# Cross attention of a decoder layer: heads in groups of four, fewer projection and turning banks, all streams written out

## The chip, the cores and the metric

The kernel runs on one core of a Trainium2 chip. The metric is the device time of one launch in microseconds (us). The core has five instruction streams that meet only at semaphores: TensorE (PE; PEld is its weight loads), VectorE (DVE), ScalarE (ACT), GpSimd (POOL) and SyncE (SP, which issues the transfers). TensorE writes its results to PSUM, eight banks of 512 fp32 columns on 128 partitions; ScalarE and VectorE read them from there.

## The reference

A decoder layer in three parts on x of 32 x 112 x 256: a causal linear attention with an MLP, a cross attention to a context of 32 x 375 x 256, and a mixture of experts, each with a normalised residual. The change is in the cross attention, whose core is

```
xn = layer_norm(x, norm_w, norm_b)
cn = layer_norm(context, ctx_norm_w, ctx_norm_b)
q = (xn @ Wq).reshape(b, n, HEADS, DIM_HEAD)
k, v = halves of cn @ Wkv
sim = jnp.einsum('bhid,bhjd->bhij', q * scale, k)
attn = jax.nn.softmax(where(context_mask, sim, neg), axis=-1)
out = jnp.einsum('bhij,bhjd->bhid', attn, v)
return out @ Wo
```

with 16 heads of 64, 112 queries and 375 keys in each of the 32 batches.

## The kernel before, in words

The three parts run one after the other (`layer1`, `layer2`, `layer3`); the change is in `layer2` alone. Every fp32 factor of a product is split into two fp16 halves, hi and lo, and a product is three matmuls (hi x hi, lo x hi, hi x lo). After a matmul group ScalarE therefore reads the bank into the high half and VectorE reads it again for the low half; only then is the bank free.

The stage works batch by batch. A batch has 16 steps s, one for each head, and the order of every engine is written out by hand in its `body(b, par)`. While head s of batch b is attended, step s also computes one of the 16 projection pieces of batch b + 1 (`PIECES`, line 820: six v pieces of 512 columns, eight k pieces of 375, two q pieces of 448) and at some steps prepares batch b + 2.

TensorE in step s (lines 1047 to 1066):

1. `turn_scores(b, s)` (1012): waits for the normalised probabilities of head s and transposes them in three pieces into one of two turning banks `t_ps[h % 2]`. It also waits until the low half of head s - 2, the last reader of that bank, is done (`pt_lo_done`).
2. `piece(b + 1, ..., s)` (967): claims the next of three projection banks `pb`, that is, waits until its user three uses before has been read, then six matmuls (v, k) or 24 (q).
3. At even s `scores` for heads s + 4 and s + 5 (1000), two heads on two halves of the array's rows, into the two score banks `s_ps[0..1]`, and `values` for heads s - 2 and s - 1 (1019), two heads on two halves of its columns, into `o_ps`. `scores` waits until `mask_max` of head s + 3 is done, `values` until the low half of head s - 1 is.
4. At s = 3 `out_rows(b - 1)` (1037), 24 matmuls of 256 columns into a projection bank (W). At s = 9 and 11 `turn_ctx` (960, C0 and C1), at s = 13 and 14 `turn_x` (955, X0 and X1): transposes of the normalised context and x of batch b + 2, each into a projection bank.

ScalarE in step s (1142 to 1161): at s = 1 and 9 `out_high` (1130), then `softmax_exp` of head s + 2 (1119), `turned_high(s)` (1125: pt_hi), `piece_high` of piece s (1104), and at s = 10, 12 the columns of C0, C1 (1097), at s = 14, 15 those of X0, X1 (1089), which free these banks.

VectorE in step s (1270 to 1304): at s = 1 and 9 `out_low` (1243), then `piece_low` of piece s - 1 (1207), which frees that piece's bank, `turned_low(s)` (1238: pt_lo), a reciprocal for head s + 2, `mask_max` of head s + 4 (1225), and at some steps a part of a layer norm: the residual at 4 (1248), statistics at 0, 1, 2 and 4 (1185), moments at 5, `norm_out` at 10, `prep_x` at 11 (1200).

POOL in step s (1396): `normalise` of head s + 2 (1391), and the masks, rstd, context rows and splits of the batches to come. SP (926) loads context and mask of each batch, 64 transfers, two batches ahead.

`pt_hi` and `pt_lo` hold four heads each (806); `turned_high(h)` waits until the values of head h - 4 are done. The uses of the projection banks are counted in the order in which TensorE makes them (`body_uses`, 836; `claim`, 951; `freed`, 881). A batch in the middle has 21 uses (16 pieces, W, two C, two X), a multiple of three, and so ScalarE, VectorE, POOL and SP run batches 2 to 29 in a loop over pairs of batches (`batches`, 914), with batch numbers and semaphore counts from registers; TensorE's stream is already written out for all 32.

```
NPB = 3
pb = [psum(f"b_pb{i}", [P, 512]) for i in range(NPB)]
s_ps = [psum(f"b_s{i}", [P, 512]) for i in range(2)]
t_ps = [psum(f"b_t{i}", [P, 512]) for i in range(2)]
o_ps = psum("b_o", [P, 512])
```

Of the kernel before, what the change touches and what calls it, by code (L numbers as in the profile page):

```python
# [757 lines left out]
def layer2(nc, a, x_sb, ident, half_neg, passed, sb_in, psum_in, sem):  # L758
# [6 lines left out]
    with stack:  # L765
# [40 lines left out]
        pt_hi, pt_lo = (sb(f"pt_{n}", [JP, 4, JT * T], F16) for n in ("hi", "lo"))  # L806
# [27 lines left out]
        PRE = (turns(0) + [("P", 0, s) for s in range(PREP_AT)] + turns(1) + [("P", 0, s) for s in range(PREP_AT, NCH)])  # L834

        def body_uses(b):

            uses = []
            for s in range(H):
                if not is_last(b):  # L840
                    uses.append(("P", s))
                if s == W_AT and not is_first(b):
                    uses.append(("W", 0))
                if has_prep(b):
                    uses += [(kind, at.index(s)) for kind, at in (("X", X_AT), ("C", C_AT)) if s in at]
            if is_last(b):
                uses.append(("W", 1))
            return uses

        def is_first(b):  # L850
            return isinstance(b, int) and b == 0

        def is_last(b):
            return isinstance(b, int) and b == B - 1

        def has_prep(b):
            return not isinstance(b, int) or b + 2 < B

        PER = len(body_uses(None))
        assert PER % NPB == 0  # L860

        def use_in(b, item):

            less = 0 if is_first(b) else PER - len(body_uses(0))
            if is_last(b):
                less += PER - len(body_uses(B - 2))
            return b, len(PRE) - less + body_uses(b).index(item)

        def use_piece(n, s):
            return (0, PRE.index(("P", 0, s))) if is_first(n) else use_in(n - 1, ("P", s))  # L870

        def use_turn(n, kind, k):
            return (0, PRE.index((kind, n, k))) if isinstance(n, int) and n < 2 else use_in(n - 2, (kind, k))

        def use_out(b):
            return use_in(b, ("W", 1)) if is_last(b) else use_in(b + 1, ("W", 0))

        def ready(use):
            return use[0] * PER + use[1] + 1

        def freed(use):
            return use[0] * (PER // NPB) + use[1] // NPB + 1

        def bank(use):
            return pb[use[1] % NPB]

        def free_of(use):
            return pb_free[use[1] % NPB]
# [22 lines left out]
        def x_row(b):  # L911
            return x_sb[:, bass.ds(b, 1), :].rearrange("p a d -> p (a d)")
# [14 lines left out]
        def _(sp):  # L927
            def load(n, par):
                settle(sp, passed, (xc_done, n - 1))
                sp.dma_start(ctx[:, par, :, :], a["ctx_1024"][bass.ds(n, 1), :, :].rearrange(  # L930
                    "a (p t) d -> p (a t) d", t=JT)).then_inc(ctx_loaded[par], 16)
                settle(sp, passed, (mask_done, n - 1))
                sp.dma_start(mask8[:, par, :], a["mask_BxS2_bf1"][bass.ds(n, 1), :].rearrange(
                    "a s -> (a s)").partition_broadcast(T)).then_inc(mask_loaded[par], 16)
# [10 lines left out]
            with sp.Fori(1, B // 2) as i:  # L945
                for par in range(2):
                    load(2 * i + par, par)

        @block.tensor
        def _(pe):  # L950
            def claim(use):
                at_least(pe, pb_free[use[1] % NPB], freed(use) - 1)
# [38 lines left out]
            def written(n, *pieces):  # L991

                last = {}
                for s in sorted(PIECES.index(piece) for piece in pieces):
                    use = use_piece(n, s)
                    last[use[1] % NPB] = use
# [3 lines left out]
            def scores(b, par, h):  # L1000

                written(b, ("q", h // 8), ("k", h // 2))
                at_least(pe, s_masked, H * b + h)
                for n, (q2, k2) in enumerate(((q2_hi, k2_hi), (q2_lo, k2_hi), (q2_hi, k2_lo))):
                    for r in range(2):
                        rows = slice(DH * r, DH * (r + 1))
                        mm = pe.matmul(s_ps[r][0:T, 0:S2], q2[rows, par, h // 2, :], k2[rows, par, h // 2, 0:S2],  # L1007
                                       start=(n == 0), stop=(n == 2))
                        if n == 2:
                            mm.then_inc(s_ready, 1)  # L1010

            def turn_scores(b, h):
                pe.wait_ge(p_norm_done, H * b + h + 1)
                at_least(pe, pt_lo_done, H * b + h - 1)
                for t in range(JT):
                    mm = pe.transpose(t_ps[h % 2][0:JP, t * T:(t + 1) * T], p_norm[:, h % 4, t * JP:(t + 1) * JP], ident[0:T, 0:T])  # L1016
                mm.then_inc(t_ready, 1)

            def values(b, par, h):
# [6 lines left out]
                c = (h // 2 % 4) * T  # L1026
                for t in range(JT):
                    keys = slice(t * T, (t + 1) * T)
                    for n, (v2, pt) in enumerate(((v2_hi, pt_hi), (v2_hi, pt_lo), (v2_lo, pt_hi))):
                        last = t == JT - 1 and n == 2  # L1030
                        for r in range(2):
                            mm = pe.matmul(o_ps[DH * r:DH * (r + 1), c:c + T], v2[:, par, t, (h + r) * DH:(h + r + 1) * DH],  # L1032
                                           pt[:, (h + r) % 4, keys], start=(t == 0 and n == 0), stop=last)
                            if last:
                                mm.then_inc(av_done, 1)
# [11 lines left out]
            def body(b, par):  # L1047
                for s in range(H):
# [3 lines left out]
                    if s % 2 == 0 and s + AHEAD < H:  # L1052
                        scores(b, par, s + AHEAD)
                    elif s % 2 == 0 and not is_last(b):
                        scores(b + 1, 1 - par, s + AHEAD - H)
                    if s % 2 == 0 and s >= 2:
                        values(b, par, s - 2)
                    elif s == 0 and not is_first(b):
                        values(b - 1, 1 - par, H - 2)
# [21 lines left out]
            for h in range(0, AHEAD, 2):  # L1081
                scores(0, 0, h)
            for b in range(B):
                body(b, b % 2)
            values(B - 1, 1, H - 2)
# [3 lines left out]
        def _(act):  # L1089
# [90 lines left out]
            batches(act, body)  # L1180
# [3 lines left out]
        def _(dve):  # L1184
            def prep_stats(n, par, tiles):
                dve.wait_ge(ctx_loaded[par], 16 * (half_of(n) + 1))
# [20 lines left out]
            def piece_low(n, par, s):  # L1207
# [15 lines left out]
                ins.then_inc(pb_free[use[1] % NPB], 1)  # L1223

            def mask_max(b, par, h):
# [5 lines left out]
                dve.tensor_tensor_reduce(s_neg[:, h % 2, :], s_ps[h % 2][0:T, 0:S2], mask_bias[:, par, :], -1.0, 3.4e38,  # L1231
# [6 lines left out]
            def turned_low(b, h):  # L1238
                dve.wait_ge(pt_hi_done, H * b + h + 1)
                dve.tensor_tensor(pt_lo[:, h % 4, :], t_ps[h % 2][0:JP, 0:JT * T], pt_hi[:, h % 4, :],  # L1240
# [65 lines left out]
            def half_of(n):  # L1306

                return n // 2 if isinstance(n, int) else halves[0]

            halves = [None]  # L1310
# [18 lines left out]
            body(0, 0)  # L1329
# [759 lines left out]
```

## Time and profile before

| | |
|---|---|
| median of 3 runs | 2374.93 us (2368.71 to 2377.71) |
| the profiled execution's own time | 2368.95 us |
| its span, first to last instruction | 2367.0 us |
| mean granted TensorE clock | 0.964 |
| busy share of the span: PE, DVE, ACT, POOL | 94%, 66%, 59%, 31% |
| cross attention: first to last turn of probabilities | 821.2 to 2038.9 us |

The window of one batch says which engine has no time left; the timelines of single engines say how long a step takes and what ended the idle time before it. TensorE's matmuls overlap, so the distance from one start to the next is what one costs, not its duration; the same holds for ScalarE and VectorE, where an instruction begins about 0.1 us before the one ahead of it is shown as ended. "x2" or "x3" is a run of like instructions shown as one line.

### The profile page before, as it was taken

The page shows a single profiled execution, that of the slowest core. Times are in us where ns is not written, and L with a number is a line of the kernel's source. Part 1 is how long each engine was busy: PE and PEld are TensorE (multiplying, and loading weights), DVE is VectorE, ACT ScalarE, POOL GpSimd, SP SyncE. Part 2 cuts the span into 40 slices and gives each one's busy share as a digit, 9 for nine tenths or more (in the row PEclk, how much of TensorE's full clock was granted, in tenths as well). Part 3 has the DMA queues.
Part 4 walks back from the last instruction along what each step waited for, and adds up shares of the span by engine and source line. Part 5 has one row for each costly group of instructions (what it writes and reads, how often), then busy time and mean ns, then how long its engine had stood idle before and what let it go on. Part 6 is the DMA issues. An engine that isn't in the chain of part 4 may idle for free. (4 is left out here: it accounts for less than half of the span.)

```text
span 2367.0 us, 60858 instructions
## 1 busy us (share of the span) xinstructions
PE 2215.9 (94%) x20706; PEld 1659.8 (70%) x20706; DVE 1552.4 (66%) x4402; ACT 1385.2 (59%) x3136; POOL 744.0 (31%) x1303
## 2 busy tenths in 40 slices
PE   5999999999996599999999999999999999779998
PEld 4776876876875367776767677777767676668886
DVE  4545545545544478777777777787777777466657
ACT  5556446446441467677676767676776767444444
POOL 1121221211211344444454544444444544100003
PEclk8999999999998799999999999999999999659999
DMA  5100000000000300000000000000000000212302
GB/s 137 36 2 1 0 0 0 0 0 0 0 1 1 100 11 14 15 9 15 9 15 10 15 9 15 12 13 15 9 15 9 15 2 2 73 22 87 106 1 63
DMA packets 45672, 50.94 MB, mean 22 GB/s; under 512 B 19120, under 2 KB 37664, under 8 KB 45504
## 3 DMA queue, kind: packets, MB, share of 16 engines
q1 hardware_dynamic: 45504, 48.45, 6.9%
q8 instruction: 136, 2.23, 0.4%
q14 instruction: 32, 0.26, 0.0%
HBM read 44.78 MB, written 3.67 MB: 20 GB/s over the span
## 5 line engine op out<-in xcount | busy, mean ns | idle before, releaser
L1393 POOL TENSOR_SCALAR p_norm<-p,p_rec 112x375 f32<-112x375 f32 x512 | 303.2, 593 | 638.2 <-DVE p_rec L1236 575.1
L1240 DVE TENSOR_TENSOR pt_lo<-b_t,pt_hi 125x336 f16<-125x336 f32 x512 | 258.0, 504 | 149.0 <-ACT pt_hi L1128 143.9
L1231 DVE CUSTOM_DVE_ANT_0 s_neg<-b_s,mask_bias 112x375 f32<-112x375 f32 x512 | 274.8, 537 | 94.0 <-PE b_s L1007 89.3
L1128 ACT ACTIVATE pt_hi<-b_t 125x336 f16<-125x336 f32 x512 | 227.3, 444 | 145.1 <-PE b_t L1016 141.3
L1122 ACT ACTIVATE p<-s_neg,neg_max 112x375 f32<-112x375 f32 x512 | 308.1, 602 | 1.3 <-DVE neg_max L1231 1.3
L1016 PE MATMUL b_t<-ident,p_norm 112*125 112x112 f32 x1536 | 274.6, 289 | 10.7 <-POOL p_norm L1393 5.4
L1016 PEld LDWEIGHTS b_t<-ident,p_norm 112*125 112x125 f32 x1536 | 216.1, 191 | 51.8 <-POOL p_norm L1393 28.9
L646 POOL TENSOR_SCALAR_AFFINE_SELECT sm<-sm 112x448 f32<-112x448 f32 x128 | 71.5, 581 | 433.1 <-ACT sm L430 433.1
L1116 ACT ACTIVATE v_hi<-b_pb 125x512 f16<-125x512 f32 x192 | 114.8, 598 | 111.3 <-PE b_pb L64 111.1
L62 PE MATMUL b_pb<-cn_hi,b_wk_hi 128*128 128x375 f16 x512 | 165.9, 324 | 1.9 <-DVE b_wk_lo L1267 1.9
L64 PE MATMUL b_pb<-cn_hi,b_wk_lo 128*128 128x375 f16 x512 | 165.1, 322 | 0.0
L63 PE MATMUL b_pb<-cn_lo,b_wk_hi 128*128 128x375 f16 x512 | 164.9, 322 | 0.0
L1113 ACT ACTIVATE k_hi<-b_pb 128x375 f16<-128x375 f32 x256 | 124.2, 485 | 61.3 <-PE b_pb L64 56.7
L430 ACT ACTIVATE sm<-a_s 112x448 f32<-112x448 f32 x128 | 62.5, 540 | 163.2 <-PE a_s L299 163.2
L62 PE MATMUL b_pb<-b_wv_hi,cn_hi 128*125 128x512 f16 x384 | 147.6, 384 | 5.3 <-issue 3.8
L64 PE MATMUL b_pb<-b_wv_hi,cn_lo 128*125 128x512 f16 x384 | 147.2, 383 | 0.0
L63 PE MATMUL b_pb<-b_wv_lo,cn_hi 128*125 128x512 f16 x384 | 147.0, 383 | 0.0
L1221 DVE SCALAR_TENSOR_TENSOR v_lo<-b_pb,v_hi 125x512 f16<-125x512 f32 x192 | 131.0, 682 | 18.2 <-ACT v_hi L1116 18.2
L1032 PE MATMUL b_o<-pt_hi,v_hi 125*64 125x112 f16 x1536 | 139.0, 223 | 1.8 <-DVE pt_lo L1240 1.8
L1216 DVE SCALAR_TENSOR_TENSOR k_lo<-b_pb,k_hi 128x375 f16<-128x375 f32 x256 | 138.3, 541 | 2.0 <-ACT k_hi L1113 2.0
L1032 PEld LDWEIGHTS b_o<-pt_hi,v_hi 125*64 125x64 f16 x1536 | 87.2, 110 | 73.0 <-issue 43.5
L1032 PE MATMUL b_o<-pt_lo,v_hi 125*64 125x112 f16 x1536 | 133.0, 215 | 0.0
(246 smaller groups left out, 6460.4 us busy)
## 6 DMA issues: line engine op xcount, KB each, us to landing
w_raw<-in_L_ffn_W_dram SPq DMA_DIRECT2D x16, 1024.0 KB, 7.4
ctx<-in_ctx_dram SPq DMA_DIRECT2D x32, 375.0 KB
out_dram<-c_z SPq DMA_DIRECT2D x8, 448.0 KB, 3.2
x_sb<-in_x_dram SPq DMA_DIRECT2D x1, 3136.0 KB, 19.1
ff<-in_L_attn_w_dram SPq DMA_DIRECT2D x2, 1024.0 KB, 7.1
b_stage<-in_L_xattn_Wkv_dram SPq DMA_DIRECT2D x2, 1024.0 KB, 10.0
mask<-in_mask_BxS_bf_dram SPq DMA_DIRECT2D x32, 41.0 KB, 2.6
a_raw<-in_L_attn_wq_dram SPq DMA_DIRECT2D x1, 1024.0 KB, 5.0
```

Source lines behind the costliest of these rows:

```text
L62: pe.matmul(out, lh, rh, start=first, stop=False)
L63: pe.matmul(out, lh, rl, start=False, stop=False)
L64: return pe.matmul(out, ll, rh, start=False, stop=last)
L1016: mm = pe.transpose(t_ps[h % 2][0:JP, t * T:(t + 1) * T], p_norm[:, h % 4, t * JP:(t + 1) * JP], ident[0:T, 0:T])
L1032: mm = pe.matmul(o_ps[DH * r:DH * (r + 1), c:c + T], v2[:, par, t, (h + r) * DH:(h + r + 1) * DH], pt[:, (h + r) % 4, keys], start=(t == 0 ...
L1122: act.activation(p32[:, h % 4, :], s_neg[:, h % 2, :], ACT.Exp, bias=neg_max[:, h % 4:h % 4 + 1], scale=-1.0, accum_out=p_sum[:, h % 4:h % ...
L1128: act.activation(pt_hi[:, h % 4, :], t_ps[h % 2][0:JP, 0:JT * T], ACT.Identity).then_inc(pt_hi_done, 1)
L1216: ins = dve.scalar_tensor_tensor(k2_lo[:, par, j, 0:S2], ps[:, 0:S2], UNSCALE, k2_hi[:, par, j, 0:S2], ALU.mult, ALU.subtract)
L1221: ins = dve.scalar_tensor_tensor(v2_lo[:, par, t, cols], ps[0:JP, :], UNSCALE, v2_hi[:, par, t, cols], ALU.mult, ALU.subtract)
L1231: dve.tensor_tensor_reduce(s_neg[:, h % 2, :], s_ps[h % 2][0:T, 0:S2], mask_bias[:, par, :], -1.0, 3.4e38, ALU.add, ALU.min, neg_max[:, h ...
L1240: dve.tensor_tensor(pt_lo[:, h % 4, :], t_ps[h % 2][0:JP, 0:JT * T], pt_hi[:, h % 4, :], ALU.subtract).then_inc(pt_lo_done, 1)
L1393: pool.tensor_scalar(p_norm[:, h % 4, :], p32[:, h % 4, :], p_rec[:, h % 4:h % 4 + 1], 0.0, ALU.mult, ALU.add).then_inc(p_norm_done, 1)
```

## The change

- `scores` and `values` run at every fourth step, for four heads: at s = 0, 4, 8 and 12 the scores of heads s + 4 to s + 7, as two pairs one after the other, into four score banks, then the values of heads s - 4 to s - 1, again pair after pair.
- The eight banks are divided anew: four score banks (two before), two projection banks (three), one turning bank (two), one for the values.
- `turn_scores(h)` waits for the low half of head h - 1, the last reader of the one turning bank.
- `pt_hi` and `pt_lo` hold eight heads; `turned_high(h)` waits for the values of head h - 8.
- A use of a projection bank waits for the use two before it. The 21 uses of a batch are no multiple of two, so the uses are numbered through in one list, and ScalarE, VectorE, POOL and SP are written out for all 32 batches, without loops and registers.

```
-        pt_hi, pt_lo = (sb(f"pt_{n}", [JP, 4, JT * T], F16) for n in ("hi", "lo"))
+        NPT = 8
+        pt_hi, pt_lo = (sb(f"pt_{n}", [JP, NPT, JT * T], F16) for n in ("hi", "lo"))
...
-        NPB = 3
+        NPB = 2
         pb = [psum(f"b_pb{i}", [P, 512]) for i in range(NPB)]
-        s_ps = [psum(f"b_s{i}", [P, 512]) for i in range(2)]
-        t_ps = [psum(f"b_t{i}", [P, 512]) for i in range(2)]
+        QUAD = 4
+        s_ps = [psum(f"b_s{i}", [P, 512]) for i in range(QUAD)]
+        t_ps = psum("b_t", [P, 512])
         o_ps = psum("b_o", [P, 512])
...
+        USES = turns(0) + [("P", 0, s) for s in range(PREP_AT)] + turns(1) + [("P", 0, s) for s in range(PREP_AT, NCH)]
+        for b in range(B):
+            USES += body_uses(b)
+        use_number = {use: i for i, use in enumerate(USES)}
...
         def freed(use):
-            return use[0] * (PER // NPB) + use[1] // NPB + 1
+            return use // NPB + 1
...
-        def batches(eng, body):
-
-            body(0, 0)
-            body(1, 1)
-            with eng.Fori(1, B // 2 - 1) as i:
-                for par in range(2):
-                    body(2 * i + par, par)
-            body(B - 2, 0)
-            body(B - 1, 1)
+        def batches(body):
+            for b in range(B):
+                body(b, b % 2)
...
             def scores(b, par, h):
 
-                written(b, ("q", h // 8), ("k", h // 2))
+                written(b, ("q", h // 8), ("k", h // 2), ("k", h // 2 + 1))
                 at_least(pe, s_masked, H * b + h)
...
+                for m in range(2):
+                    for n, (q2, k2) in enumerate(((q2_hi, k2_hi), (q2_lo, k2_hi), (q2_hi, k2_lo))):
+                        for r in range(2):
+                            rows = slice(DH * r, DH * (r + 1))
+                            mm = pe.matmul(s_ps[2 * m + r][0:T, 0:S2], q2[rows, par, h // 2 + m, :], k2[rows, par, h // 2 + m, 0:S2],
+                                           start=(n == 0), stop=(n == 2))
...
             def turn_scores(b, h):
                 pe.wait_ge(p_norm_done, H * b + h + 1)
-                at_least(pe, pt_lo_done, H * b + h - 1)
+                at_least(pe, pt_lo_done, H * b + h)
...
             def values(b, par, h):
...
-                pe.wait_ge(pt_lo_done, H * b + h + 2)
+                pe.wait_ge(pt_lo_done, H * b + h + QUAD)
...
+                for first in range(h, h + QUAD, 2):
+                    c = (first // 2 % 4) * T
...
-                    if s % 2 == 0 and s + AHEAD < H:
+                    if s % QUAD == 0 and s + AHEAD < H:
                         scores(b, par, s + AHEAD)
...
-                    if s % 2 == 0 and s >= 2:
-                        values(b, par, s - 2)
+                    if s % QUAD == 0 and s >= QUAD:
+                        values(b, par, s - QUAD)
...
             def turned_high(b, h):
                 act.wait_ge(t_ready, H * b + h + 1)
-                at_least(act, av_done, H * b + h - 3)
-                act.activation(pt_hi[:, h % 4, :], t_ps[h % 2][0:JP, 0:JT * T], ACT.Identity).then_inc(pt_hi_done, 1)
+                at_least(act, av_done, H * b + h + 1 - NPT)
+                act.activation(pt_hi[:, h % NPT, :], t_ps[0:JP, 0:JT * T], ACT.Identity).then_inc(pt_hi_done, 1)
```

## Rows read from the trace of the kernel before

**Rows 1.** Windows, one batch. PE, PEld, DVE, ACT, POOL busy (count); PEclk, DMA share, GB/s.

```profile
941.20:979.40 38.20, 37.71 (x405) 27.10 (x405) 29.64 (x96) 26.73 (x70) 17.86 (x33) 1.00 0.05 14
```

**Rows 2.** Tile b_t: duration min/median/max in ns, first and last start in us.

```profile
L1016 PE MATMUL b_t<-ident,p_norm x1536: 260/273/552, 821.2 to 2038.9; 112*125 112x112 f32 x192
```

**Rows 3.** Timeline of TensorE, step 10: start us, duration us, what, count.

```profile
1500.44 0.32 PE L64 MATMUL b_pb<-cn_hi,b_wk_lo 128*128 128x375 f16 x1
1500.70 0.37 PE L1007 MATMUL b_s<-k_hi,q_hi 64*112 64x375 f16 x2
...
1501.06 0.32 PE L1007 MATMUL b_s<-k_lo,q_hi 64*112 64x375 f16 x2
1501.31 0.24 PE L1032 MATMUL b_o<-pt_hi,v_hi 125*64 125x112 f16 x2
...
1501.73 0.21 PE L1032 MATMUL b_o<-pt_hi,v_lo 125*64 125x112 f16 x2
1501.87 0.58 PE L1016 MATMUL b_t<-ident,p_norm 112*125 112x112 f32 x3
1502.29 0.38 PE L62 MATMUL b_pb<-b_wv_hi,cn_hi 128*125 128x512 f16 x1
```

**Rows 4.** Timeline of TensorE: turns and pieces of steps 4, 6, 7 and 9.

```profile
1485.32 0.48 PE L1016 MATMUL b_t<-ident,p_norm 112*125 112x112 f32 x3
1485.64 0.38 PE L62 MATMUL b_pb<-b_wv_hi,cn_hi 128*125 128x512 f16 x1
...
1488.62 0.33 PE L62 MATMUL b_pb<-cn_hi,b_wk_hi 128*128 128x375 f16 x1
...
1489.58 0.48 PE L1016 MATMUL b_t<-ident,p_norm 112*125 112x112 f32 x3
...
1497.63 0.58 PE L1016 MATMUL b_t<-ident,p_norm 112*125 112x112 f32 x3
```

**Rows 5.** Timeline of ScalarE, steps 4 to 14: high halves, exp, C and X columns.

```profile
1485.84 0.45 ACT L1128 ACTIVATE pt_hi<-b_t 125x336 f16<-125x336 f32 x1 [1.81 <-PE b_t L1016]
...
1489.78 0.48 ACT L1113 ACTIVATE k_hi<-b_pb 128x375 f16<-128x375 f32 x1 [0.51 <-PE b_pb L64]
1490.16 0.60 ACT L1122 ACTIVATE p<-s_neg,neg_max 112x375 f32<-112x375 f32 x1
...
1490.75 0.44 ACT L1128 ACTIVATE pt_hi<-b_t 125x336 f16<-125x336 f32 x1
...
1501.18 0.66 ACT L1101 ACTIVATE cn<-b_pb,b_bc,b_gc 128x375 f32<-128x375 f32 x1
...
1509.75 0.60 ACT L1116 ACTIVATE v_hi<-b_pb 125x512 f16<-125x512 f32 x1 [0.31 <-PE b_pb L64]
1510.24 0.44 ACT L1094 ACTIVATE xt<-b_pb,b_bx,b_gx 128x112 f32<-128x112 f32 x1
```

**Rows 6.** Timeline of VectorE, steps 2 to 11: low halves, mask_max, prep_x.

```profile
1481.75 0.54 DVE L1216 SCALAR_TENSOR_TENSOR k_lo<-b_pb,k_hi 128x375 f16<-128x375 f32 x1
1482.20 0.51 DVE L1240 TENSOR_TENSOR pt_lo<-b_t,pt_hi 125x336 f16<-125x336 f32 x1
...
1482.69 0.53 DVE L1231 CUSTOM_DVE_ANT_0 s_neg<-b_s,mask_bias 112x375 f32<-112x375 f32 x1
1483.15 0.08 DVE L1231 DVE_READ_ACCUMULATOR2_ANT neg_max<- 112x1 f32 x1
...
1486.32 0.51 DVE L1240 TENSOR_TENSOR pt_lo<-b_t,pt_hi 125x336 f16<-125x336 f32 x1 [2.22 <-ACT pt_hi L1128]
...
1499.37 0.50 DVE L1240 TENSOR_TENSOR pt_lo<-b_t,pt_hi 125x336 f16<-125x336 f32 x1
...
1503.92 0.67 DVE L1204 TENSOR_SCALAR xn<-x_sb,b_mom,b_rstd 112x256 f32 x1
```

**Rows 7.** Timeline of TensorE, early in the stage: a piece after an idle time.

```profile
856.10 0.43 PE L62 MATMUL b_pb<-b_wv_hi,cn_hi 128*125 128x512 f16 x1 [1.47 <-DVE k_lo L1216]
```

**Rows 8.** Windows, the stretch behind that piece, columns as in rows 1.

```profile
857.10:860.20 3.10, 3.10 (x28) 1.56 (x27) 1.67 (x6) 1.52 (x4) 2.11 (x4) 0.50 0.00 0
```

More of the change, by code:

```diff
@@ L840, in body_uses @@
                 if not is_last(b):
[L841 removed]
+                    uses.append(("P", b + 1, s))
                 if s == W_AT and not is_first(b):
[L843 removed]
+                    uses.append(("W", b - 1, 0))
                 if has_prep(b):
[L845 removed]
+                    uses += [(kind, b + 2, at.index(s)) for kind, at in (("X", X_AT), ("C", C_AT)) if s in at]
@@ L846, in body_uses @@
             if is_last(b):
-                uses.append(("W", 1))
+                uses.append(("W", b, 0))
             return uses
         def is_first(b):
-            return isinstance(b, int) and b == 0
+            return b == 0
         def is_last(b):
-            return isinstance(b, int) and b == B - 1
+            return b == B - 1
         def has_prep(b):
[L857 to L867, printed above, removed]
+            return b + 2 < B
@@ L944, in _ @@
                     load(1, 1)
-            with sp.Fori(1, B // 2) as i:
-                for par in range(2):
-                    load(2 * i + par, par)
+            for n in range(2, B):
+                load(n, n % 2)
         @block.tensor
@@ L951, in claim @@
             def claim(use):
-                at_least(pe, pb_free[use[1] % NPB], freed(use) - 1)
+                at_least(pe, free_of(use), freed(use) - 1)
                 return bank(use)
@@ L995, in written @@
                     use = use_piece(n, s)
-                    last[use[1] % NPB] = use
+                    last[use % NPB] = use
                 for use in last.values():
@@ L1022, in values @@
                     written(b, *(("v", j) for j in range(2 * JT)))
-                pe.wait_ge(pt_lo_done, H * b + h + 2)
+                pe.wait_ge(pt_lo_done, H * b + h + QUAD)
                 if h % 8 == 0:
                     at_least(pe, o_lo_done, 2 * b + h // 8)
[L1026 to L1035, printed above, removed]
+                for first in range(h, h + QUAD, 2):
+                    c = (first // 2 % 4) * T
+                    for t in range(JT):
+                        keys = slice(t * T, (t + 1) * T)
+                        for n, (v2, pt) in enumerate(((v2_hi, pt_hi), (v2_hi, pt_lo), (v2_lo, pt_hi))):
+                            last = t == JT - 1 and n == 2
+                            for r in range(2):
+                                i = first + r
+                                mm = pe.matmul(o_ps[DH * r:DH * (r + 1), c:c + T], v2[:, par, t, i * DH:(i + 1) * DH],
+                                               pt[:, i % NPT, keys], start=(t == 0 and n == 0), stop=last)
+                                if last:
+                                    mm.then_inc(av_done, 1)
             def out_rows(b):
@@ L1080, in _ @@
                 piece(0, 0, s)
-            for h in range(0, AHEAD, 2):
+            for h in range(0, AHEAD, QUAD):
                 scores(0, 0, h)
-            for b in range(B):
-                body(b, b % 2)
-            values(B - 1, 1, H - 2)
+            batches(body)
+            values(B - 1, 1, H - QUAD)
             out_rows(B - 1)
@@ L1179, in _ @@
                 softmax_exp(0, h)
-            batches(act, body)
+            batches(body)
             out_high(B - 1, 1)
@@ L1239, in turned_low @@
                 dve.wait_ge(pt_hi_done, H * b + h + 1)
-                dve.tensor_tensor(pt_lo[:, h % 4, :], t_ps[h % 2][0:JP, 0:JT * T], pt_hi[:, h % 4, :],
+                dve.tensor_tensor(pt_lo[:, h % NPT, :], t_ps[0:JP, 0:JT * T], pt_hi[:, h % NPT, :],
                                   ALU.subtract).then_inc(pt_lo_done, 1)
@@ L1328, in _ @@
                 sum_reciprocal(0, h)
-            body(0, 0)
-            body(1, 1)
-            with dve.Fori(1, B // 2 - 1) as i:
-                halves[0] = i + 1
-                for par in range(2):
-                    body(2 * i + par, par)
-            body(B - 2, 0)
-            body(B - 1, 1)
+            batches(body)
             out_low(B - 1, 1)
@@ L1429, in _ @@
                 normalise(0, h)
-            body(0, 0)
-            body(1, 1)
-            with pool.Fori(1, B // 2 - 1) as i:
-                halves[0], halves[1] = i + 1, i
-                for par in range(2):
-                    par_of[0] = 1 - par
-                    body(2 * i + par, par)
-            body(B - 2, 0)
-            body(B - 1, 1)
+            batches(body)
             residual_rstd(B - 1)
```

52 lines of the change are left out of this document (19 added, 33 removed).

## The prediction

> **What bounds the kernel now.** I first cut the cross attention by windows of one batch: TensorE is busy 37.71 of 38.20 us at the full clock of 2.4 GHz, VectorE 29.64, ScalarE 26.73, and the DMA engines 0.05 of the time [rows 1]. The turns of the probabilities run from 821.2 to 2038.9 us, 1217.7 us for 32 batches, or 38.05 each [rows 2]. So this stage is half of the span and TensorE's own work sets it; about 0.5 us a batch is waiting. Second, the timeline of TensorE through an even step shows what the change aims at: the group of scores and values, which uses half tiles of the array, has gaps where it begins, in its middle and where it ends [rows 3]. Third, the timelines of ScalarE and VectorE give the time that a bank takes to come free, because the change takes one projection bank and one turning bank away [rows 4 to 6].
>
> **What it gives: fewer switches.** The last projection matmul starts at 1500.44 and would end its 0.16 turn at 1500.60; the next piece starts at 1502.29. Less the turn's 0.32 (1485.32 to 1485.64 [rows 4]) the group costs 1.37 us. Its matmuls alone, at the cadence inside it, are 3 pairs of 0.16 and 9 of 0.05 (1501.31 to 1501.73 for 8), 0.95 together. So entering, changing and leaving cost 0.42 [rows 3]. A group of four heads does the same work with one such price for two: 0.42 saved four times a batch, 1.7 us, or 54 us over 32 batches. No row shows a group of four; the saving lies between 0 and this, and I take all of it, since inside the group the cadence stays even from one key tile to the next. The Trainium skill (TensorEngine Tiling, Key Properties) says that a change of tiling mode drains the array, and TensorE: Matmul & The Clock Gate (Step-by-step) puts a drain at about 128 cycles: three drains would be 0.16 us a group and 20 us in all, an estimate. The measured 0.42 decides.
>
> **What the one turning bank costs.** turn_scores(h) must now wait for pt_lo(h-1), the VectorE read of the only bank, and the piece, scores and values of that step stand behind it on TensorE. From a turn's start pt_hi can begin after 0.52 [rows 4, 5], pt_lo 0.48 later [rows 5, 6], and lasts 0.50; with 0.05 for the semaphore (an estimate) the bank is free 1.03 after pt_hi begins, 1.55 after the turn at best. A step without scores has 0.32 of turn and 0.96 of k piece (1488.62 to 1489.58), 1.30 for a v piece (by its 512 columns for 375), 1.2 for a q piece (24 at 0.05). On ScalarE k_hi begins 0.20 after its piece, holds the engine 0.38, and exp 0.59 more before pt_hi [rows 5]; so pt_hi is late by the piece before it.
>
> **What the two projection banks cost.** A use waits for the use two before it, and a piece's bank is free only after its low half. On VectorE this stands behind pt_lo of the step, reciprocal and mask_max: 0.49 and 0.46, so 0.95 after pt_lo begins, then about 0.55 for k, 0.72 for v [rows 6]. Between plain steps the wait for pt_lo covers this. It doesn't where a C or X turn stands between two pieces: there the next piece takes the bank of the piece just done.
>
> **A batch worked through.** I start at the turn of step 4, after the long output projection, with all engines caught up. A group of four lasts 1.27 (1500.60 to the turn at 1501.87) and another 0.95, 2.2 us, and the turn behind it 0.42 in place of 0.32 [rows 3]. Waits of TensorE, in us:
> - Steps 4 to 8. The turn of 4 at 0, group to 3.80, turn 5. Before turn 6: pt_lo(5) at 4.90, k2 done at 5.18, wait 0.27. Before 7: k_hi, exp, pt_hi at 6.35, so 7.38 against 6.96, 0.42. Before 8: 9.22 against 8.99, 0.23.
> - Steps 8 to 12. Turn 9 at 13.02. The output's read stands ahead there, so pt_lo(9) is 1.74 after the turn as now [rows 4, 6]; C0 waits 0.47 for v3's low half and turn 10 another 0.12. k4 wants k3's bank: its low half begins at 14.76+0.95, free at 16.31, 0.69. v4 wants C0's bank, which ScalarE reads (0.66) behind k4's high half: 0.20+0.38+0.66+0.05 after k4, less the turn, 0.98.
> - Steps 12 to 0. k5 wants v4's bank, whose low half stands behind prep_x (0.67): 1.31. Before turn 14 0.15; v5 for k6's bank 0.69. X1 wants X0's bank, read by ScalarE (0.44) only behind v5's high half (0.49): 1.18. Before turn 0 0.28; v0 for X1's bank 0.48.
> - Steps 0 to 4. Turn 2, by the same 1.74+0.55 after turn 1: 0.91. Turn 3: 0.46. The output projection of step 3 lets all catch up.
>
> Sums: 0.92, 2.26, 4.09 and 1.37, so 8.6 us of waits. The present 0.5 goes into them. A batch becomes 38.05 - 1.7 - 0.5 + 8.6, 6.4 us longer. Of 32 batches 30 (0 to 29) hold the C and X turns: 192 us. Batch 30 has pieces but no such turns, batch 31 no pieces, and the 16 pieces ahead of the loop go through two banks: some 4 us for the three. Other parts of the kernel don't change. The profiled execution took 2368.95 us, 1.95 of it outside its span of 2367.0, 0.25% under the median of 2374.93. With 196 us more I predict **2565 us**.
>
> **What costs nothing.** Eight turned tiles in place of four only move a wait of ScalarE back; four score banks let VectorE take four heads without waiting for TensorE between, and TensorE's wait for mask_max is as now, for the head before. Values wait for pt_lo of the step before, which the turn has just waited for. The written-out streams issue the same instructions and the same 64 loads in the same order on SP; POOL keeps its order, two steps ahead of the turns. Their code is longer, and the DMA engines that bring it are idle 0.95 of the time [rows 1]. The trace shows no loop's end as a wait; I take 0, with 10 us either way, inside the range. If this cover were gone, an engine that fetches late would delay pt_hi or pt_lo, now on TensorE's path.
>
> **Rivals.**
> (a) *The clock falls too.* Where a piece waited 1.47 us for a bank at 856 us, the granted clock was 0.50, 1.2 GHz, from 857.1 to 860.2 [rows 7, 8], so 1.55 us of work was lost. My waits come in pairs of about 1 us round C0 to k5 and v5 to X1. One such fall a batch is 31 times 1.55, 48 us: 2613; two make 2661. Against: each wait is shorter than 1.47. The Trainium skill (TensorE: Matmul & The Clock Gate, A second HAM failure mode) tells that cycling through PSUM banks with small idle times makes the clock swing between its levels. That trace agrees with it for one wait, at a start with three banks.
> (b) *Only the turning bank waits*, the piece banks being free sooner than I placed them. Of my waits those before turns sum to 2.84; 2.84 - 1.7 - 0.5 is 0.6 a batch: 2388. Against: the order on ScalarE (high half, then X or C) is fixed in the code, and so is the low half behind mask_max.
> (c) *Other side: TensorE stays the bound* and the 54 us come: 2315. It needs the bank of the turn to be free within the 1.28 us of turn and k piece. It decides there: the rows give 1.55 at best, and 8 of 16 pieces are k. For it speaks only that VectorE has 8.6 us of idle time a batch.
> (d) *The grouping doesn't do what it says*: each pair inside the four pays the price again. Then 54 us are missing: 2619.
>
> **How the numbers follow.** Forecast 0.66; (a) 0.12, (b) 0.10, (c) 0.07, (d) 0.05. My waits rest on in-order queues and on durations that repeat within hundredths; a third of them too many or too few is 2.9 us a batch, 86 us. The range 2470 to 2640 takes this, (d) and one clock fall a batch; (b), (c) and two falls lie outside, 0.2. A difference under 0.5%, 12 us, can hardly be told from no change here. (b) lies near that: 0.03 for same; faster 0.06, slower 0.91.
>
> **What would show it.** In the profile after: TensorE's share in a batch's window near 36 of 44.5 us; idle time before the turns ended by pt_lo, before pieces by k_lo, v_lo and by ScalarE's cn and xt; a wait of about 1.2 us before the second X turn; entering and leaving gaps four times a batch. Wrong if a batch takes under 40 us, if the piece matmuls show no wait for low halves, or if the clock leaves 1.00 in the middle of the stage.

## The result, and the profile after

The changed kernel takes 2597.89 us (median of 4 runs, 2590.72 to 2599.37) against 2374.6 beside it (2368.71 to 2377.71): a ratio of 1.0945, 95% interval 1.0914 to 1.0977. It is slower by 223 us; 2565 was predicted, with a range of 2470 to 2640.

The first view is again a window of one batch, in the middle of the stage, with the columns of [rows 1]:

```profile
1244.54:1289.69 45.15, 38.66 (x405) 27.19 (x406) 30.19 (x95) 26.82 (x71) 17.85 (x32) 1.00 0.04 11
```

Against [rows 1] the batch takes 45.15 us in place of 38.20. TensorE is busy for 38.66 of them, so 6.5 us of it stand still where 0.5 did, and the clock is granted in full. No other engine has become busy: VectorE is at 30.19, ScalarE at 26.82. Where every engine has idle time, a chain that goes from one engine to the next sets the pace; the rows below show it.

The turns answer to [rows 2]:

```profile
L1003 PE MATMUL b_t<-ident,p_norm x1536: 261/273/550, 833.3 to 2268.0; 112*125 112x112 f32 x192
```

From the first to the last turn there are 1434.7 us where there were 1217.7: 217 of the 230 us by which the profiled execution is longer (2599.37 against 2368.95 of its own time). The first turn starts 12 us later, but that is the execution and not the change: in an experiment below that goes through the same two banks it starts at 822.3, and in one with three at 829.6.

A group of four heads, on TensorE's timeline, answers to [rows 3]:

```profile
1501.57 0.32 PE L64 MATMUL b_pb<-cn_hi,b_wk_lo 128*128 128x375 f16 x1
1501.83 0.37 PE L994 MATMUL b_s<-k_hi,q_hi 64*112 64x375 f16 x2
1502.03 0.32 PE L994 MATMUL b_s<-k_hi,q_lo 64*112 64x375 f16 x2
1502.19 0.32 PE L994 MATMUL b_s<-k_lo,q_hi 64*112 64x375 f16 x2
1502.35 0.32 PE L994 MATMUL b_s<-k_hi,q_hi 64*112 64x375 f16 x2
...
1503.92 0.58 PE L1003 MATMUL b_t<-ident,p_norm 112*125 112x112 f32 x3
1504.34 0.32 PE L62 MATMUL b_pb<-cn_hi,b_wk_hi 128*128 128x375 f16 x1
```

The second pair of scores (1502.35) follows the first at the cadence of 0.16 and pays nothing. The piece ends at 1501.57 + 0.16, the next begins at 1504.34; less 0.32 of turn that is 2.29 us, of which six pairs at 0.16 and 18 at 0.05 are 1.86. One price of 0.43 is paid for four heads, as [rows 3] showed 0.42 for two.

The waits of TensorE, from the table of waits (us in total, times, longest):

```profile
PE b_t L1003 <- DVE pt_lo L1228: 74.7, 198, 1.7
PE b_pb L62 <- DVE v_lo L1209: 34.5, 33, 4.2
PE b_pb L944 <- ACT xt L1082: 33.4, 30, 1.1
PE b_pb L62 <- ACT cn L1089: 24.7, 31, 0.8
PE b_pb L62 <- DVE k_lo L1204: 21.8, 59, 0.4
PE b_pb L950 <- DVE v_lo L1209: 16.4, 30, 0.5
...
PE b_pb L62 <- ACT xt L1082: 7.0, 30, 0.2
```

All seven lines are waits for a bank: the first for the one turning bank, the others for one of two projection banks. They sum to 212.5 us. Where they stand in a batch is seen on the timeline, of which mainly the instructions that waited are shown; the number in brackets is the idle time before the instruction:

```profile
1523.80 0.48 PE L1003 MATMUL b_t<-ident,p_norm 112*125 112x112 f32 x3
...
1528.65 0.32 PE L63 MATMUL b_pb<-cn_lo,b_wk_hi 128*128 128x375 f16 x1
1528.81 0.32 PE L64 MATMUL b_pb<-cn_hi,b_wk_lo 128*128 128x375 f16 x1
1529.36 0.55 PE L1003 MATMUL b_t<-ident,p_norm 112*125 112x112 f32 x3 [0.22 <-DVE pt_lo L1228]
...
1531.27 0.55 PE L1003 MATMUL b_t<-ident,p_norm 112*125 112x112 f32 x3 [0.18 <-DVE pt_lo L1228]
1531.66 0.38 PE L62 MATMUL b_pb<-b_wv_hi,cn_hi 128*125 128x512 f16 x1
...
1533.28 0.55 PE L1003 MATMUL b_t<-ident,p_norm 112*125 112x112 f32 x3 [0.17 <-DVE pt_lo L1228]
...
1539.24 0.51 PE L950 MATMUL b_pb<-ident,xc 125*128 125x125 f32 x3 [0.55 <-DVE v_lo L1209]
...
1540.55 0.33 PE L62 MATMUL b_pb<-cn_hi,b_wk_hi 128*128 128x375 f16 x1 [0.35 <-DVE k_lo L1204]
...
1542.81 0.43 PE L62 MATMUL b_pb<-b_wv_hi,cn_hi 128*125 128x512 f16 x1 [0.81 <-ACT cn L1089]
...
1545.92 0.33 PE L62 MATMUL b_pb<-cn_hi,b_wk_hi 128*128 128x375 f16 x1 [0.97 <-DVE v_lo L1209]
...
1551.78 0.43 PE L62 MATMUL b_pb<-b_wv_hi,cn_hi 128*125 128x512 f16 x1 [0.39 <-DVE k_lo L1204]
...
1554.40 0.29 PE L944 MATMUL b_pb<-ident,xn 112*128 112x112 f32 x1 [1.11 <-ACT xt L1082]
...
1556.25 0.55 PE L1003 MATMUL b_t<-ident,p_norm 112*125 112x112 f32 x3 [0.22 <-DVE pt_lo L1228]
...
1563.04 0.55 PE L1003 MATMUL b_t<-ident,p_norm 112*125 112x112 f32 x3 [0.96 <-DVE pt_lo L1228]
```

The turn of step 4 is at 1523.80, that of step 8 at 1533.28, 9.48 us later. No bracket of this batch is over 1.11 us. The chain behind the first three waits is seen in two rows of VectorE's timeline:

```profile
1530.62 0.51 DVE L1228 TENSOR_TENSOR pt_lo<-b_t,pt_hi 125x336 f16<-125x336 f32 x1
...
1532.63 0.51 DVE L1228 TENSOR_TENSOR pt_lo<-b_t,pt_hi 125x336 f16<-125x336 f32 x1 [0.30 <-ACT pt_hi L1116]
```

The low halves begin at 1530.62 and 1532.63, the turns that wait for them at 1531.27 and 1533.28, both 0.65 later.

### The profile page after: what moved, and what is told of

Read it like the earlier page. It is cut to its first block and busy times, and to the rows that moved or that the text cites. A ratio compares the mean times of both kernels' runs of the same rounds, so it can differ in the third digit from the quotient of the medians.

```text
span 2597.7 us, 57772 instructions
## 1 busy us (share of the span) xinstructions
PE 2257.2 (87%) x20706; PEld 1670.3 (64%) x20706; DVE 1568.6 (60%) x4402; ACT 1389.6 (53%) x3136; POOL 742.7 (29%) x1303
## 5 line engine op out<-in xcount | busy, mean ns | idle before, releaser
L1003 PE MATMUL b_t<-ident,p_norm 112*125 112x112 f32 x1536 | 282.3, 293 | 82.2 <-DVE pt_lo L1228 74.7
L1003 PEld LDWEIGHTS b_t<-ident,p_norm 112*125 112x125 f32 x1536 | 210.2, 189 | 170.3 <-issue 129.3
L62 PE MATMUL b_pb<-cn_hi,b_wk_hi 128*128 128x375 f16 x512 | 166.8, 326 | 47.4 <-DVE v_lo L1209 34.5
L1021 PE MATMUL b_o<-pt_hi,v_hi 125*64 125x112 f16 x1536 | 127.3, 219 | 1.1 <-DVE pt_lo L1228 1.1
L1021 PE MATMUL b_o<-pt_hi,v_lo 125*64 125x112 f16 x1536 | 124.3, 215 | 0.0
L1021 PE MATMUL b_o<-pt_lo,v_hi 125*64 125x112 f16 x1536 | 124.3, 215 | 0.0
```

The source lines that it names most:

```text
L62: pe.matmul(out, lh, rh, start=first, stop=False)
L1003: mm = pe.transpose(t_ps[0:JP, t * T:(t + 1) * T], p_norm[:, h % 4, t * JP:(t + 1) * JP], ident[0:T, 0:T])
```

## The experiments

The theory after the result was that of the prediction: banks that come free late, less a saving of 1.7 us a batch. Left open were how the loss is divided between the two kinds of bank, whether grouping saves at all, and whether writing out the loops costs. In the tables a batch is the time from the first to the last turn divided by 32, as it was for [rows 2] (38.05), and a ratio is to the kernel before on the same chip, with its 95% interval.

### Giving banks back, with the grouping kept

Four kernels group by four. To have banks to spare they keep two score banks, in which the second pair of scores of a group is written over the first. They leave out, then, the scores of two heads in four; every instruction still runs, but the scores of a group are reported ready only when all four are written. The rest is the changed kernel with this diff or a part of it:

```diff
-        s_ps = [psum(f"b_s{i}", [P, 512]) for i in range(QUAD)]
+        s_ps = [psum(f"b_s{i}", [P, 512]) for i in range(2)]
-        NPB = 2
+        NPB = 3
-        t_ps = psum("b_t", [P, 512])
+        t_ps = [psum(f"b_t{i}", [P, 512]) for i in range(2)]
-                at_least(pe, pt_lo_done, H * b + h)
+                at_least(pe, pt_lo_done, H * b + h - 1)
```

**four_2p_1t**, the control (two projection banks, one turning bank):

> Control for the three runs beside it. Leaves out: of each four heads the scores of the first two are overwritten by those of the last two in the same two score banks before anything reads them, so two score banks suffice and two banks are spare; all instructions, waits and orders of the changed kernel stay, only the first score of a group is ready 0.5 us later. Banks as in the change (two projection, one turning). Theory (waits for the lost banks set the time): 2598 within 15, since the late score meets VectorE idle. Rival (it is the group of four itself that starves VectorE and ScalarE): slower still, 2615 or more, because each group's first score comes later.

**four_2p_2t**, with the second turning bank:

> As the control, with a second turning bank and nothing else changed; groups of four heads, two projection banks. Theory: the waits before turns (2.84 us of my 8.6 a batch) go, the 5.8 before pieces and C and X turns stay: 5.8 - 1.7 - 0.5 is 3.6 a batch over before, about 2480 (2450 to 2520). Rival, only the turning bank counts: 2330 or less. Rival, the grouping itself: over 2570.

**four_3p_1t**, with the third projection bank:

> As the control, with a third projection bank and nothing else changed; groups of four heads, one turning bank. Theory: the 5.8 us of waits before pieces, C and X turns go; the waits before turns stay and grow, since a wait before a piece gave ScalarE time that is now missing: 3 to 4.5 us in place of 2.84, so 0.8 to 2.3 a batch over before: 2400 to 2445. Rival, only the projection banks count: 2330 or less. Rival, the grouping itself: over 2570.

**four_3p_2t**, with both:

> As the control, with the banks of before (three projection, two turning); groups of four heads. Theory: the switches that are saved, 1.7 us a batch or 54 us, come out nearly whole, because TensorE is the bound again: 2320 to 2345. Rival, the grouping itself (steps without scores are too short for VectorE's 1.40 us a step, the fourth too long): 2375 or more even with these banks. Rival, a group of four saves no switch: 2365 to 2380, with gaps inside the group.

| kernel | us, median | ratio | batch |
|---|---|---|---|
| four_2p_1t | 2601.17 | 1.0984 (1.0919 to 1.105) | 45.18 |
| four_2p_2t | 2581.96 | 1.0868 (1.0811 to 1.0925) | 44.46 |
| four_3p_1t | 2514.65 | 1.0583 (1.052 to 1.0647) | 42.29 |
| four_3p_2t | 2392.3 | 1.0081 (1.0054 to 1.0109) | 38.50 |

The control stands for the changed kernel within 0.35 us a batch (45.18 against 44.83). The other three missed their theory, all in one direction; four_2p_2t and four_3p_2t came out where the rival "the grouping itself" had them. But four_3p_2t, 209 us under the control, shows that most of the loss is the banks'. One turning bank given back brings 0.72 us a batch, one projection bank 2.89, both together 6.68. So the losses overlap: with one of the two banks back, the other still holds TensorE. In the table of waits of four_3p_1t those before turns have grown from 74.7 to 129.1 us:

```profile
PE b_t L1003 <- DVE pt_lo L1228: 129.1, 261, 2.0
```

And with all banks there, the grouping makes the kernel 0.8% slower than before, not faster by 54 us. The table of waits of four_3p_2t shows two waits that no theory had expected there:

```profile
PE b_t L1003 <- POOL p_norm L1369: 57.0, 97, 3.8
PE b_pb L62 <- ACT xt L1082: 17.8, 30, 0.6
```

The largest of these in a batch is 0.99 us, before the turn of step 8. Three steps of four have now only a turn and a piece, some 1.3 to 1.6 us on TensorE. VectorE's timeline of four_3p_2t in these steps, of which only the low halves of turns and one reciprocal are shown:

```profile
1496.47 0.50 DVE L1228 TENSOR_TENSOR pt_lo<-b_t,pt_hi 125x336 f16<-125x336 f32 x1
...
1498.20 0.49 DVE L1228 TENSOR_TENSOR pt_lo<-b_t,pt_hi 125x336 f16<-125x336 f32 x1
1498.61 0.15 DVE L1224 RECIPROCAL p_rec<-p_sum 112x1 f32<-112x1 f32 x1
...
1499.67 0.49 DVE L1228 TENSOR_TENSOR pt_lo<-b_t,pt_hi 125x336 f16<-125x336 f32 x1
```

The low halves are 1.73 and 1.47 us apart with nothing idle between, so VectorE needs as long for such a step as TensorE or longer, and the reciprocal that GpSimd needs for a head stands behind the low halves. GpSimd itself makes the rows of the batch after next in steps 5 and 6. The normalised head comes late. At the largest wait it is GpSimd's order that counts, as its rows and the turn show:

```profile
1498.39 1.04 POOL L1331 TENSOR_TENSOR b_rstd<-b_rstd,half_neg 128x4 f32<-128x4 f32 x1
...
1500.13 0.60 POOL L1369 TENSOR_SCALAR p_norm<-p,p_rec 112x375 f32<-112x375 f32 x1
...
1500.78 0.58 PE L1003 MATMUL b_t<-ident,p_norm 112*125 112x112 f32 x3 [0.99 <-POOL p_norm L1369]
```

The reciprocal of head 8 is done at 1498.76, but GpSimd is then at the rstd of the batch after next, and normalises the head only at 1500.13. The scores that are reported late in these four kernels may have a part in such waits; how large it is wasn't tested.

### Unrolling alone, and the banks alone

**two_3p_2t** is before's grouping by two and before's banks, in the written-out form and with room for eight turned heads. Its diff to the changed kernel, in part:

```diff
-        NPB = 2
+        NPB = 3
-        QUAD = 4
...
-                    if s % QUAD == 0 and s + AHEAD < H:
+                    if s % 2 == 0 and s + AHEAD < H:
```

> Scores and values in pairs as before, three projection banks, two turning banks and two score banks as before; only the loops over the batches are written out on every engine. If writing out costs nothing, as my prediction has it (0, give or take 10 us): 2373 us, between 2363 and 2383, and a batch period of 38.3 us. Rival: writing out is itself part of the loss (more instructions to fetch on five engines); then 2385 us or more, with idle time of an engine that nothing releases.

It took 2373.63 us, ratio 0.9996 (0.9968 to 1.0024), a batch 37.99. Writing out costs nothing here, and neither does the room for eight heads.

**two_2p_1t** is the same with two projection banks and one turning bank:

> The new banks without the new grouping: scores and values in pairs at every second step, but two projection banks and one turning bank (two score banks, so two banks stay unused). My prediction charged the 8.6 us of waits per batch to the banks; if a bank's chain is what costs whatever the grouping, the time is 2374 + 30 x 8.6 = about 2630, and above 2600 at least, since no switches are saved. Rival that the first four runs suggest: the waits are so long because grouping leaves three steps in four with a turn and a piece alone, which are shorter than the bank's way through ScalarE and VectorE; with pairs every second step has 1.2 us of other work, and only the two steps of each four without it, and the steps with a turn of the inputs, wait: 3 to 5 us per batch, 2465 to 2525.

It took 2567.35 us, ratio 1.0827 (1.077 to 1.0885), a batch 43.98; this lies between the two expectations. The banks alone cost 5.99 us a batch with heads in pairs. The uneven steps make it worse, but less than the rival had it: with the banks of the change, the grouping adds 0.85 (44.83 of the changed kernel against 43.98), net of what it saves in switches. The bank waits in its table:

```profile
PE b_t L1003 <- DVE pt_lo L1228: 61.0, 72, 1.7
PE b_pb L62 <- DVE v_lo L1209: 37.0, 63, 4.2
PE b_pb L62 <- DVE k_lo L1204: 22.2, 60, 0.4
PE b_pb L62 <- ACT xt L1082: 19.9, 30, 0.7
```

The turns wait 72 times in place of 198, since every second step has scores and values that hide the bank's way; the wait before the X turn and that for cn are gone (one of 1.2 us is left), and that for xt behind the X turn has grown from 7.0 to 19.9 us.

### The order on ScalarE

**cols_first** is the changed kernel with the columns of a C or X turn ahead of the step's piece on ScalarE:

```diff
                     turned_high(b, s)
+                    if has_prep(b):
+                        if s - 1 in X_AT:
+                            x_columns(b + 2, X_AT.index(s - 1))
...
                     if not is_last(b):
                         piece_high(b + 1, 1 - par, s)
```

> The changed kernel with one thing moved: ScalarE copies the columns of a turned input (X and C) ahead of the step's piece instead of behind it. In the changed kernel the piece after such a turn waits 1.11, 0.23, 0.81 us for the bank and the X turn 1.1; theory: those banks come free 0.5 us earlier, at four places of each batch, and 1.2 to 2 us of 6.9 come back: 2540 to 2565 us. Rival: the piece's own eviction is then later by the time of the columns, and the next piece waits for that instead: 2590 to 2605, no change.

It took 2544.31 us, ratio 1.0728 (1.0683 to 1.0773), a batch 43.32: 1.5 us back. The three waits for cn and xt (24.7, 33.4 and 7.0 us) are gone from its table, and the wait for v_lo has grown from 34.5 to 65.3:

```profile
PE b_pb L62 <- DVE v_lo L1209: 65.3, 63, 4.2
```

So both theories were at work: of the 65.1 us of waits that are gone, 30.8 came back before the pieces that are now later. The order in which one engine reads the banks is a part of the price of a bank.

### Why the grouping alone does not pay

**early_norm** is four_3p_2t with the reciprocal first on VectorE and GpSimd's rows in step 4; the last statistics and the moments that these rows need go to steps 3 and 4, one earlier each, which the cut leaves out:

```diff
+                    if s + 2 < H:
+                        sum_reciprocal(b, s + 2)
...
                     if s > 0 and not is_last(b):
                         piece_low(b + 1, 1 - par, s - 1)
-                        if s == 5:
+                        if s == 4:
                             prep_rstd(b + 2)
-                        if s == 6:
                             prep_rows(b + 2, par)
```

> Grouping by four with three projection and two turning banks (as four_3p_2t, with the scores of the first two heads of each four left out in the same way), which took 2392 us; here VectorE's reciprocal of a head's sum stands first in its step instead of behind the piece's and the turn's low halves, and the moments and the normalised context rows of the batch after next are made in step 4 instead of 5 and 6. Theory: the grouping does save TensorE its 1.7 us per batch, and gives it back because in the short steps 5 to 8 the normalised head comes late (0.99 us of wait at step 8 and 0.6 more elsewhere); with the chain ahead of it shorter, 30 x 1.5 us come back: 2347 us, between 2335 and 2365. Rival: VectorE has 1.75 us of work per step against TensorE's 1.2 us in a short one, so the wait only moves to the low half of a turn or of a piece: 2380 to 2395.

It took 2479.62 us, ratio 1.0462 (1.0416 to 1.0508), a batch 41.13: a miss by both theories. On GpSimd's timeline the context rows stand ahead of the normalised heads in program order, and they wait for moments that VectorE makes late in step 4:

```profile
1510.67 0.24 POOL L1329 TENSOR_SCALAR b_rstd<-b_mom 128x4 f32<-128x4 f32 x1 [4.15 <-DVE b_mom L1185]
...
1513.00 1.62 POOL L1343 TENSOR_SCALAR xc<-ctx,b_rstd,b_shift 125x256 f32<-125x256 f32 x3 [0.24 <-POOL b_shift L1335]
1514.60 1.16 POOL L1369 TENSOR_SCALAR p_norm<-p,p_rec 112x375 f32<-112x375 f32 x2
```

On TensorE the turn of step 7 waits for that, and the clock falls behind it:

```profile
1515.24 0.58 PE L1003 MATMUL b_t<-ident,p_norm 112*125 112x112 f32 x3 [2.68 <-POOL p_norm L1369]
1515.66 0.38 PE L62 MATMUL b_pb<-b_wv_hi,cn_hi 128*125 128x512 f16 x1
...
1516.45 0.63 PE L62 MATMUL b_pb<-b_wv_hi,cn_hi 128*125 128x512 f16 x1
```

The window of that stretch, with the columns of [rows 1]:

```profile
1516.10:1519.20 3.10, 3.10 (x11) 2.02 (x10) 0.98 (x4) 1.44 (x5) 1.17 (x2) 0.51 0.32 113
```

In the same piece a matmul's time goes from 0.38 to 0.63, and over these 3.1 us the granted clock is 0.51, the level of 1.2 GHz. The mean granted clock of the execution is 0.938, where the other kernels of this case have 0.955 to 0.966. One wait of 2.68 and some 1.5 us of work lost to the clock are most of the 4.45 us between this batch and the next kernel's.

**late_prep** keeps the reciprocal first and moves GpSimd's work behind the short steps; statistics and moments stand where four_3p_2t has them:

```diff
-                        if s == 5:
+                        if s == 7:
                             prep_rstd(b + 2)
-                        if s == 6:
+                        if s == 8:
                             prep_rows(b + 2, par)
```

> Grouping by four with three projection and two turning banks once more (as four_3p_2t, 2392 us, with the scores of the first two heads of each four left out in the same way); VectorE's reciprocal stands first in its step, and GpSimd makes the rows of the batch after next in steps 7 and 8, behind the short steps, instead of 5 and 6 (early_norm put them into step 4, where they waited for their moments and held back a normalised head by 2.68 us). Theory: grouping saves 1.7 us per batch on TensorE, and what ate it was the late normalised head in the short steps; without it 35 to 45 us come back: 2350 us, between 2335 and 2366, thus faster than the kernel before. Rival: VectorE's 1.75 us per step against 1.2 us of TensorE's in a short step hold it whichever operation comes first: 2378 to 2395, with the waits moved to low halves.

It took 2332.08 us, ratio 0.9819 (0.9786 to 0.9851), a batch 36.68: 60 us less than four_3p_2t, and a little better than the theory's range. The table of waits still has these two of those that four_3p_2t had:

```profile
PE b_t L1003 <- POOL p_norm L1369: 7.7, 5, 3.8
PE b_pb L62 <- ACT xt L1082: 5.5, 30, 0.4
```

These two waits are 49.3 and 12.3 us shorter, together about the 60 us by which the kernel is faster. Which of the two moves, the reciprocal's or GpSimd's, brings how much was not tested apart.

**two_late** is the control, the same order with heads in pairs (the diff of late_prep with the reciprocal first, on two_3p_2t):

> The control for late_prep (2332 us) and val4_plus (2337 us): the reordering alone (reciprocal first, GpSimd's rows in steps 7 and 8) with scores and values in pairs and the banks of before, loops written out. If the 42 us of late_prep are the grouping's saving on TensorE, the pairs gain nothing by the order, since they hardly wait for normalised heads (3 us in all): 2373 us, between 2363 and 2381. Rival: the order itself is what gained; then 2335 to 2355.

It took 2362.95 us, ratio 0.9956 (0.9933 to 0.9979), a batch 37.58. The order alone brings 0.4%, which neither theory had. So of late_prep's gain 0.90 us a batch, 29 us over 32, is the grouping's (37.58 to 36.68). By the count of groups the switches cost 1.7 us less; that half of it came back as many small delays in the short steps, some tenths around the X turns, was read from the timeline and not tested.

### A version that beats both kernels

**val4** computes everything, with the banks of before, scores in pairs and only the values in fours:

```diff
-                    if s % 2 == 0 and s >= 2:
-                        values(b, par, s - 2)
+                    if s % QUAD == 0 and s >= QUAD:
+                        values(b, par, s - QUAD)
```

> The whole computation with the banks of before (three projection, two turning, two score banks): scores in pairs at every second step, values of four heads together at every fourth, loops written out. The round trip of TensorE through the values' tiling falls away at one of two steps. If that is about 40% of the 0.42 us that a round of scores and values costs, 4 x 0.17 x 32 = 22 us: 2352 us, between 2335 and 2366, where the steps stay long enough. Rival: as with the grouping by four, the uneven steps give it back through waits for normalised heads: 2368 to 2395.

**val4_plus** adds the order of late_prep and the columns first:

> As val4, with the reciprocal first, GpSimd's rows in steps 7 and 8, and ScalarE's columns of a turned input ahead of the step's piece. If val4 waits for normalised heads, this takes it away: 2350 us, between 2335 and 2362; if val4 does not wait for them, it is equal to val4 within 6 us.

| kernel | us, median | ratio | batch |
|---|---|---|---|
| val4 | 2348.8 | 0.9908 (0.9883 to 0.9933) | 37.40 |
| val4_plus | 2336.72 | 0.9867 (0.9836 to 0.9899) | 37.03 |

Both lie within their ranges, and in val4_plus TensorE's waits for normalised heads are down from 13.3 us to 2.2. Values need no more banks when they are grouped, only more room for turned tiles. The window of a batch of val4_plus, with TensorE busy for all but 0.26 us:

```profile
1236.53:1273.76 37.23, 36.97 (x405) 26.97 (x406) 29.15 (x96) 26.46 (x71) 17.80 (x32) 1.00 0.05 13
```

## Why the prediction was right, and where its steps were not

**The saving** of one price per removed group, 1.7 us a batch, was right in size: 0.43 is paid for four heads. That rules out rival (d). The estimate of 0.16 us a group, worked out from the Trainium skill (TensorEngine Tiling (Array Packing), Key Properties; TensorE: Matmul & The Clock Gate, Step-by-step), is too low beside the measured 0.42 and 0.43.

**The waits**, 8.6 us by hand, held as a sum. From the turn of step 4 the prediction had the turn of step 8 at 9.22 us; the rows above give 9.48. To compare single places, one has to count as the prediction did, from start to start. A bracket counts only from where the last matmul is shown as ended. The matmuls of a k piece start 0.16 apart (1528.65 and 1528.81), but each is shown for 0.32, so the turn at 1529.36 is 0.39 late by starts and has 0.22 in its bracket. All brackets are short by about 0.16. By starts, C0 waits 0.71 where 0.47 was predicted, the piece behind cn 0.98 for 0.98, k5 1.13 for 1.31, the X1 turn 1.28 for 1.18, turn 2 1.12 for 0.91. Over the batch the waits before turns come to 3.3 us (2.84 predicted), the others to 5.6 (5.8 predicted): 8.8 for 8.6.

**The term that was mis-sized** is the bank's way at one turn. I put 0.55 from the start of pt_lo to the turn (0.50 and an estimate of 0.05 for the semaphore); it is 0.65, so the semaphore's share is 0.14. A turn that had to wait also lasts 0.39 to the next piece (1531.27 to 1531.66) in place of 0.32. With seven such turns in a batch the waits are 0.4 us and the turns 0.5 longer than I had them, and the waits before pieces, k5 above all, give 0.2 back: 0.7 by this count. Measured is 0.5: from the turn of step 0 to that of the next batch there are 45.15 us, and before there were 38.24 and 38.31 in turn, so a batch in the middle is 6.9 longer, and 6.4 was predicted. That the sum came out closer than its parts is luck. Over batches 0 to 29 that makes 205 us where the prediction had 192. The last term, 4 us for batch 30, batch 31 and the pieces ahead, was too small: batch 30 is 4.6 longer and batch 31, which has turns but no pieces, 7.3. Together that is 217 for 196. The other 12 us by which 2565 fell short lie before the first turn and are the profiled executions' own.

**TensorE's busy time** was to be near 36 us of a batch and is 38.66. The granted clock doesn't explain it, being 1.00; the way of counting does. Before each of 14 waits in a batch the last matmul is shown as busy for about 0.16 us in which the next could already have begun, 2.3 us in all, and 36.3 are left.

**The division between the banks** was wrong, though it didn't touch the sum. The prediction priced the waits before turns (2.84) and those before pieces each for itself; the experiments show that the losses overlap (0.72, 2.89 and 6.68). With only the turning bank gone a batch is 3.79 us longer than with all banks there (four_3p_1t, 42.29, against four_3p_2t, 38.50). So 2.84, on which rival (b) was priced, is no price of its own: with the turning bank alone gone the time was 2515 us and not 2388. The waits before pieces in the table above rule that rival out for the changed kernel.

**What costs nothing.** Writing out the loops: shown, 0.9996. The step that failed is "POOL keeps its order, two steps ahead of the turns". Counted in steps it does, but the grouping makes three steps in four short, and in four_3p_2t TensorE waits 57 us for GpSimd's normalised heads. In the changed kernel the bank waits hide this: there it is 3.9 us, and with the turning bank back (four_2p_2t) 40.4. Had rival (c) been right about the banks, the time would still have been near the 2392 of four_3p_2t and not 2315.

**The clock**, rival (a), did not fall: 1.00 in the window above, with idle times of up to 1.11 us. The Trainium skill's sentence on cycling through PSUM banks (TensorE: Matmul & The Clock Gate, A second HAM failure mode) is not borne out by this kernel, which does that all through the stage. In the middle of the stage the fall that [rows 8] showed came again in early_norm alone, behind 2.68 us.

## What to carry to other kernels

The price of a bank is not its own wait: it depends on how much other work lies between two uses of it and on the order in which the reading engines come to it, so the losses of two banks don't add, and they are tested best with one, the other and both given back. Grouping work on the bound engine makes its steps uneven; engines that run a fixed number of steps ahead lose their lead in the short ones, and their order has to be moved before the saving shows. If only one of two grouped operations needs more banks, group the other: values in fours brought 0.9% by themselves and 1.3% with the orders on VectorE, GpSimd and ScalarE mended, where the order on VectorE and GpSimd alone had brought 0.4%.

## What was not expected of the hardware

A release from VectorE to TensorE took 0.14 us from the end of pt_lo to the turn, where I had 0.05. The clock stayed at 1.00 with some 6.5 us of idle time in each batch in pieces of up to 1.11 us, and was 0.51 over 3.1 us behind a single wait of 2.68 us, in a batch that held hardly any other.
